# First loads, late loads and ScalarE's order in a transformer layer on eight cores

## What was changed

Three chunks of x and of panel 0 of wq are loaded as f32 by the hardware queues of SyncE and ScalarE, and cast by VectorE and ScalarE. The software queue starts when the first of them is there, and takes the other 13 chunks of x and of wq's panel 0 in four pieces of 3 or 4 chunks, where it took them one by one. Three loads of GpSimd behind the output product wait for all transposes of x1. ScalarE's x1 in place goes between other evictions. The last group's wait for ScalarE is split by half.

```diff
-    xt = dram("xt", [128, DC, T], F32, kind="ExternalInput")
+    xa_in = dram("xa_in", [128, DC, TO], F32, kind="ExternalInput")
+    xb_in = dram("xb_in", [128, DC, TO], F32, kind="ExternalInput")
...
+    s_sx = [sb(f"s_sx{c}", TO, F32, RA + 4 * KB * c) for c in range(CA)]
+    s_sw = [sb(f"s_sw{c}", 512, F32, RA + 16 * KB + 2 * KB * c) for c in range(CA)]
...
         def gpsimd_prog(e):
-            def chunk(c):
-                e.dma_start(xa[:, c, :], xt[:, c, 0:TO]).then_inc(d_fst[c], 16)
-                e.dma_start(ring[0][:, c, :], wq[0, :, c, :]).then_inc(d_fst[c], 16)
-
-            for c in range(CA):
-                chunk(c)
+            e.wait_ge(d_sx[0], 16)
             for n in range(1, NP):
                 e.dma_start(ring[n][:, 0:CA, :], wq[n, :, 0:CA, :]).then_inc(d_wa[n], 16)
-            for c in range(CA, DC):
-                chunk(c)
+            for k, (c0, c1) in enumerate(PIECES):
+                e.dma_start(xa[:, c0:c1, :], xa_in[:, c0:c1, :]).then_inc(d_w0[k], 16)
+                e.dma_start(ring[0][:, c0:c1, :], wq[0, :, c0:c1, :]).then_inc(d_w0[k], 16)
...
             e.wait_ge(p_o, 32)
+            for t in d_tx:
+                e.wait_ge(t, 8 * NS)
             e.dma_start(s_sd[:, :], sd[:, :]).then_inc(d_sd, 16)
             e.dma_start(s_su[1][:, :], su[:, GS * 128:2 * GS * 128]).then_inc(d_su[1], 16)
             e.dma_start(s_bdnl[:, :], bdnl[:, :]).then_inc(d_bdnl, 16)
...
         def sync_prog(e):
+            for c in range(CA):
+                e.dma_start(s_sx[c][:, :], xa_in[:, c, :]).then_inc(d_sx[c], 16)
...
         def tensor_prog(e):
             for c in range(CA):
-                e.wait_ge(d_fst[c], 32)
+                e.wait_ge(v_cx, c + 1)
+                e.wait_ge(a_cw, c + 1)
                 for i in range(8):
                     mm = q_product(0, i, c, 0, CA - 1)
...
             for k, (c0, c1) in enumerate(PIECES):
+                e.wait_ge(d_w0[k], 32)
                 if k < 3:
                     for c in range(c0, c1):
-                        e.wait_ge(d_fst[c], 32)
...
                 else:
-                    for c in range(c0, c1):
-                        e.wait_ge(d_fst[c], 32)
...
             def down_lora_in(g, m):
                 for b in range(2):
                     bank = bank_dn(m + b)
+                    if g == NG - 1:
+                        e.wait_ge(a_up, 16 * NG - 1 + b)
...
                 else:
-                    e.wait_ge(a_up, 16 * NG)
                     e.wait_ge(d_bdnl, 16)
                     down_lora_in(g, NM * g)
...
         def scalar_prog(e):
+            for c in range(CA):
+                e.dma_start(s_sw[c][:, :], wq[0, :, c, :]).then_inc(d_sw[c], 16)
...
+            for c in range(CA):
+                e.wait_ge(d_sw[c], 16)
+                e.activation(ring[0][:, c, :], s_sw[c][:, :], AF.Copy).then_inc(a_cw, 1)
...
             t1_evict(1)
+            for s in range(3):
+                x1_inplace(s)
             for u in range(4):
                 up_evict(u, 1)
-            for u in range(4, GS):
-                for b in range(2):
-                    up_evict(u, b)
-                    x1_inplace(2 * (u - 4) + b)
+            for s in range(3, 6):
+                x1_inplace(s)
+            for u in range(4, 6):
+                up_evict(u, 0)
+                up_evict(u, 1)
+            for s in range(6, NS):
+                x1_inplace(s)
+            for u in range(6, GS):
+                up_evict(u, 0)
+                up_evict(u, 1)
...
         def vector_prog(e):
+            for c in range(CA):
+                e.wait_ge(d_sx[c], 16)
+                e.tensor_copy(xa[:, c, :], s_sx[c][:, :]).then_inc(v_cx, 1)
...
+                    if g == 0:
+                        e.wait_ge(v_cx, CA)
+                        e.wait_ge(a_cw, CA)
                     e.tensor_add(qT[:, c, b * 512:b * 512 + 512], pb[g % 8][:, :],
                                  s_qp[g][:, :]).then_inc(v_q, 1)
```

More of the change, by code:

```diff
@@ L161, in build_program @@
             "d_cst", "d_adn", "d_xh", "d_res", "d_bob"))
-        d_fst = [S(f"d_fst{c}") for c in range(DC)]
+        d_sx = [S(f"d_sx{c}") for c in range(CA)]
+        d_sw = [S(f"d_sw{c}") for c in range(CA)]
+        d_w0 = [S(f"d_w0{k}") for k in range(len(PIECES))]
         d_wa = [S(f"d_wa{n}") for n in range(NP)]
@@ L179, in build_program @@
             "p_cq", "p_t1", "p_up", "p_ad", "p_dn"))
[L181 to L185, removed]
+        a_ld, a_cw, a_qa, a_ev, a_sd, a_t1, a_up, a_x1, a_n2 = (S(n) for n in (
+            "a_ld", "a_cw", "a_qa", "a_ev", "a_sd", "a_t1", "a_up", "a_x1", "a_n2"))
+        v_cst, v_cx, v_q, v_cacc, v_cq, v_mx, v_sm, v_nrm, v_bo = (S(n) for n in (
+            "v_cst", "v_cx", "v_q", "v_cacc", "v_cq", "v_mx", "v_sm", "v_nrm", "v_bo"))
         v_o, v_bn, v_ag, v_rs, v_x1, v_nm = (S(n) for n in (
@@ L220, in gpsimd_prog @@
                         e.dma_start(xb[:, 4 * k:4 * k + 4, :],
-                                    xt[:, 4 * k:4 * k + 4, TO:T]).then_inc(d_xh, 16)
+                                    xb_in[:, 4 * k:4 * k + 4, :]).then_inc(d_xh, 16)
             for n in range(NP):
@@ L907 @@
         in_maps.append({
-            "xt": np.ascontiguousarray(xp.reshape(T, DC, 128).transpose(2, 1, 0)),
+            "xa_in": np.ascontiguousarray(xp[0:TO].reshape(TO, DC, 128).transpose(2, 1, 0)),
+            "xb_in": np.ascontiguousarray(xp[TO:].reshape(TO, DC, 128).transpose(2, 1, 0)),
             "xn": panels(xp),
```

## The program it belongs to

```python
B, S, H = (4, 2048, 2048)          # feed forward width 8192, rank 16
qkv = jnp.einsum('bsh,oh->bso', x, w_qkv) + b_qkv
q, k, v = jnp.split(qkv, 3, axis=-1)
probs = jax.nn.softmax(jnp.einsum('bqh,bkh->bqk', q, k) / jnp.sqrt(H), axis=-1)
out = jnp.einsum('bsh,oh->bso', jnp.einsum('bqk,bkh->bqh', probs, v), w_out) + b_out
x = _layernorm(x + out)
w_up = dequant4bit(w_up_q, w_up_scale).T        # (q - 7.5) * scale of each block of 64
y1 = x @ w_up + b_up + x @ w_up_lora_a @ w_up_lora_b
x2 = jax.nn.relu(y1)
w_down = dequant4bit(w_down_q, w_down_scale).T
y2 = x2 @ w_down + b_down + x2 @ w_down_lora_a @ w_down_lora_b
x = _layernorm(x + y2)
```

## Baseline

| | |
|---|---|
| time, median of 3 runs | 1637.11 us (1634.35 to 1776.95) |
| profiled execution: its time, its span | 1637.18 us, 1635.6 us |
| spans of the 8 cores | 1624.7 to 1635.6 us |
| mean granted TensorE clock, cores 0 to 7 | 0.996, 0.993, 0.996, 0.993, 0.996, 0.993, 0.996, 0.994 |
| TensorE busy | 1596.0 us, 98% |
| VectorE, ScalarE busy | 670.4 us, 216.3 us |
| TensorE's waits: L322 for wq; L449 for s_x1T | 17.1 us; 10.2 us |
| TensorE's waits for ScalarE (L610): L502; L493 | 2.8 us; 1.1 us |

### Its profile

How to read it: one execution, slowest core, us unless ns; L and a number is a source line. 1 busy time by engine, 2 the same in 40 slices (tenths; PEclk the granted TensorE clock), 3 DMA queues, 4 the chain that set the end, 5 groups by cost and what they waited for, 6 DMA issues and landing times.

```text
span 1635.6 us, 18894 instructions; the slowest of 8 cores (1624.7 to 1635.6 us)
## 1 busy us (share of the span) xinstructions
PE 1596.0 (98%) x7504; PEld 713.8 (44%) x7504; DVE 670.4 (41%) x707; ACT 216.3 (13%) x357; POOL 69.3 (4%) x132
## 2 busy tenths in 40 slices
PE   7899999999999999979999999999999999999998
PEld 3344444444444444434444444444444444444443
DVE  0135002320300034716567555355455455554557
ACT  4001111221112200115011010010010110110112
POOL 6010000000101000000000000000000000000000
PEclk9999999999999999989999999999999999999999
DMA  9999634229544541663012021030020120110113
GB/s 140 163 151 167 110 57 78 39 42 279 78 78 73 82 80 36 103 110 97 14 32 65 14 58 39 14 84 26 22 69 20 29 69 13 52 39 13 33 52 155
DMA packets 71187, 117.63 MB, mean 72 GB/s; under 512 B 37568, under 2 KB 39616, under 8 KB 69824
## 3 DMA queue, kind: packets, MB, share of 16 engines
q0 software_dynamic: 19968, 55.55, 22.2%
q1 hardware_dynamic: 51136, 60.88, 13.7%
HBM read 155.18 MB, written 8.39 MB: 100 GB/s over the span
## 4 chain that ended last, share of the span: by engine, by line
PE 92%; DMA 4%; DVE 2%; POOL 1%; issue 1%; ACT 0%; DVEq 0%; ACTq 0%; SPq 0%; POOLq 0%
PE pb L502 27%; PE pb L461 26%; PE pb L316 20%; PE pb L402 7%; PE pb L439 5%; PE pb L322 5%; DMA s_ring<-wq 2%; DMA s_x1T<-s_x1b 2%; PE pb L477 1%; DVE s_x1b L818 1%; POOL s_xa L199 1%; POOL s_ring L200 0%; PE pb L493 0%; PE pb L506 0%; PE pb L449 0%
## 5 line engine op out<-in xcount | busy, mean ns | idle before, releaser
L502 PE MATMUL pb<-s_dw,s_x 128*128 128x512 bf16 x2048 | 451.5, 380 | 3.0 <-ACT s_x L610 2.8
L461 PE MATMUL pb<-s_x1T,s_uw 128*128 128x512 bf16 x2048 | 449.0, 379 | 0.0
L502 PEld LDWEIGHTS pb<-s_dw,s_x 128*128 128x128 bf16 x2048 | 200.0, 98 | 247.9 <-issue 9.6
L461 PEld LDWEIGHTS pb<-s_x1T,s_uw 128*128 128x128 bf16 x2048 | 197.8, 98 | 241.3 <-issue 7.2
L770 DVE TENSOR_TENSOR s_acc<-pb,s_acc 128x512 f32<-128x512 f32 x224 | 154.0, 691 | 193.4 <-PE pb L502 192.8
L698 DVE SCALAR_TENSOR_TENSOR s_uw<-s_uq,s_su 128x2048 bf16<-128x2048 int8 x64 | 146.5, 2288 | 181.1 <-PE pb L477 174.9
L610 ACT ACTIVATE s_x<-pb,s_bu 128x512 bf16<-128x512 f32 x128 | 81.4, 686 | 758.8 <-PE pb L477 713.7
L715 DVE SCALAR_TENSOR_TENSOR s_dw<-s_dq,s_sd 128x2048 bf16<-128x2048 int8 x64 | 145.9, 2284 | 6.7 <-DMA s_dq<-wd 6.7
L322 PE MATMUL pb<-s_xa,s_ring 128*128 128x512 bf16 x512 | 116.6, 391 | 17.2 <-DMA s_ring<-wq 17.1
L316 PE MATMUL pb<-s_qT,s_ring 128*128 128x512 bf16 x512 | 110.7, 379 | 0.0
L316 PE MATMUL pb<-s_pT,s_ring 128*128 128x512 bf16 x512 | 110.7, 379 | 0.0
(11 more groups left out here) (74 smaller groups left out, 522.6 us busy)
## 6 DMA issues: line engine op xcount, KB each, us to landing
s_uq<-wu SPq DMA_DIRECT2D x64, 256.0 KB, 2.7
s_dq<-wd SPq DMA_DIRECT2D x32, 512.0 KB, 3.9
s_ring<-wk POOLq DMA_DIRECT2D x16, 512.0 KB, 23.4
s_ring<-xn POOLq DMA_DIRECT2D x16, 512.0 KB, 12.9
s_acc<-xr SPq DMA_DIRECT2D x8, 1024.0 KB, 17.3
s_ring<-wv POOLq DMA_DIRECT2D x16, 512.0 KB, 13.2
s_ring<-wo POOLq DMA_DIRECT2D x16, 512.0 KB, 11.8
y<-s_acc SPq DMA_DIRECT2D x16, 512.0 KB, 3.2
```

Of the source, the lines that this page charges most:

```text
L461: mm = e.matmul(pb[g % 4][:, :], uw[u % 4][:, c, :], x1T[:, c, b * 512:b * 512 + 512], start=(c == 0), stop=(g % 4 == 3 and c == DC - 1))
L502: mm = e.matmul(pb[bank][:, :], x2[:, i, s * 128:(s + 1) * 128], dt[:, i, :], start=(i == 0), stop=(i == GS - 1 and g < NG - 1))
```

## Expected

TensorE, busy 98% of the span, was taken as the bound; 4 + 12.8 + 2.5 + 0.5 = 19.8 us of waits and low clock, taken as 18 us, gave 1619 us, range 1608 to 1633.

## Timing with the edit

The edit saved 1.2% of the run time.

The kernel after takes 1616.07 us (median of 4 runs, 1615.84 to 1616.21), the kernel before beside it 1634.35 us (median of 3, 1633.89 to 1637.11): 18.3 us less. The ratio is 0.9881 (95% interval 0.9869 to 0.9893), by which it is 19.4 us less, 17.5 to 21.4.

A forecast was written before the change was run, and what follows sets the result against it.

The forecast's parts named there:

- x1's transposes: Before the second half of t1: holding three late loads removes 10.2 us of TensorE wait and 2.6 us of low clock, 12.8 us.
- The held loads: Three late GpSimd loads: they feed work whose results TensorE wants only tens of us later.
- ScalarE's order: At the down product: 2.5 us of TensorE's 2.8 us wait for ScalarE go.
- the split wait: Last wait for ScalarE: splitting it into two gives 0.5 us.
- The head: Loads of x and wq at the kernel's start: 4 us, from 3 us earlier data and 1 us of clock.
- earlier data: Start of the kernel: hardware loads starting sooner and larger pieces with fewer, longer rows bring data 3 us earlier.
- The clock at the head: After the first stage's stand: a shorter stand raises the 0.95 clock, worth up to 2.7 us, of which 1 taken.
- The total: Whole kernel: 19.8 us on the slowest core's chain, taken as 18 us because other cores then set the end.
- The other side: Loads at the start: f32 chunks' extra 1.2 MB costs 7.5 us, with new waits and transposes slow by themselves; about 1646 us.

## Afterwards

### Why the prediction was right

The main cause is the holding back of three late loads. Before, 1280 KB of loads (s_sd, s_su, s_bdnl) were issued from 688.6 us on, while the last transposes of x1 were under way; a transpose then took up to 21.7 us to land, where 4.3 us is the median. TensorE stood up to 10.2 us in front of the second half of t1 (the low-rank product, first to read the transposes) and ran at 0.63 of its clock for 7 us behind that. Putting these loads back at once, alone, made the kernel after 10.5 us slower (1626.57 against 1616.07 us); holding them, alone, made the kernel before faster by 10.6 us of the 19.4 us that the ratio of the whole change gives.

- **x1's transposes: forecast 12.8 us.** The sum was 10.2 us of wait plus 0.37 x 7 us of low clock. With the loads held alone, the stretch from t1 to the first down product went from 79.8 to 66.8 us on the core that was slowest before: 13.0 us. The time of the kernel gained 10.6 us by it, since the cores do not wait alike (2.5 to 10.2 us before) and another one then ends last.
- **The mechanism: transposes and loads share the DMA engines.** With one load of 256 KB issued early the worst transpose landed after 7.8 to 9.4 us, with all three (1280 KB) after 17.0 to 20.6 us, with none after at most 6.2 us. So it goes with the bytes in flight, not with the mere presence of a load; all these loads came from GpSimd's software queue, and no run issues them from another one. The Trainium skill says, in "DMA: Bandwidth & Descriptors", section "Queues, rings and completion order", that each DMA engine goes round its queues packet by packet; the landings agree with such sharing, but no run here shows the order of packets.
- **The held loads cost nothing.** They were issued at 697 instead of 689 us, and VectorE stood 16.8 us for s_sd after (it stood 6.7 us at that place before), but the first down product, which needs what VectorE makes of it, came at 748.4 us without a wait.
- **ScalarE's order: forecast 2.5 us, and 0.5 us for the split wait.** This step was sized too small. The forecast took the wait alone and left out the clock behind it: the first 64 down products took 15.66 us before, at 0.83 over the 10 us behind the stand, and 13.98 us after. In the traces the order gave 2.9 us up to the first down product and 1.7 us of clock; the split wait gave 0.7 us (1.1 to 0.4). Together that is 5.3 us on the core, and 4.4 us by the ratios of the runs with and without it. One core before shows the price of the clock by itself: on core 1 the same stand of 2.81 us was followed by a clock of 1.00, and the 64 products took 13.97 us.
- **The head: forecast 4 us, 3 of them by earlier data.** Between the slowest cores the query product ended 3.4 us earlier; with the head's old loads put back the kernel took 1619.33 us, so the head is worth 3.3 us by the medians and 4.4 us by the ratios. The data did come 3 us earlier (53.46 against 56.44 us), but of the two reasons given, an early start and larger pieces, only the second carried it: with the larger pieces undone and the f32 start kept, the last piece was there at 54.0 to 57.0 us, as with the old loads (53.8 to 57.1), and the kernel took 1618.02 us. That the 3 us came out as said is in part luck.
- **The clock at the head: forecast 1 us.** Less came: on the slowest core the shorter stand of 3.77 us was still followed by a low clock. Over the 10 us behind the stand it was 0.74, where before it was 0.70: 0.4 us. On core 5, whose last stand is 1.62 us, it stayed at 1.00.
- **The total: forecast 18 us.** The sum on the slowest core's chain was 19.8 us and came to 21.5 us between the slowest spans: the transposes as forecast, ScalarE's part 2.3 us more, the head 0.6 us less. Of the 19.8 us the forecast took 18 for the kernel, since other cores would then end last; 18.3 us by the medians, 19.4 by the ratio, came. The forecast of 1619 us was counted from 1637.11 us; the kernel before beside the kernel after took 1634.35 us, and that start is most of what lies between 1619 and 1616.07 us.
- **The other side: bytes written twice.** The forecast named them as the strongest way to a slower kernel, at 7.5 us of about 9, the rest without a price. They did come, but early: up to 9 us core 0 moved 155 GB/s, where it was 76 before, and over the first 20 us the f32 start carried 1.2 MB more, about what f32 adds. By this estimate the early start and the added bytes cancel, and so neither shows at the end of the load phase; no run starts early without the added bytes, so the cause is argued and not shown. What the start did give is the first product: on the eight cores it started at 6.7 to 9.3 us, before at 8.3 to 10.6 us.

### What to carry to other kernels

A load that nobody needs soon can still set the time, when it is issued beside a transfer on the critical path: read the worst landing, not the median, and look at what was issued just then. A stand of TensorE can cost more than its length: here 2.8 us of wait cost 4.5 on seven cores of eight, because the clock fell behind it. When a load phase fills the DMA engines, count the bytes: an early start that also writes more of them gave nothing at the end of the phase, while larger pieces brought it from 55.2 to 52.9 us (median of the cores).

### What the runs showed of the hardware that was not expected

- A 32 KB load issued on a hardware queue behind three f32 chunks of 512 KB landed after 10.1 to 17.7 us; before the change, with no chunk in front of it, it took 2.5 to 3.2 us. Its place in the queue is not all of it: issued first on the software queue, with the same chunks in flight on the other queues, it still took 7.6 to 10.8 us. Removing the stand that followed moved the wait to the last piece and left the time at 1616.26 us.
- The clock after a stand is not a function of its length alone. In the kernel before, a stand of 2.81 us in front of the first down product was followed by a mean of 0.83 over 10 us on core 5 and by 1.00 on core 1:

```profile
767.00:777.00 10.00, 9.36 (x36) 3.98 (x37) 2.74 (x5) 4.93 (x4) 0.00 (x0) 0.83 0.10 27
```

```profile
764.00:774.00 10.00, 9.51 (x45) 4.35 (x46) 3.38 (x6) 4.78 (x4) 0.00 (x0) 1.00 0.10 27
```

- The granted clock in these traces is either full or half (0.50 from 712 to 720 us before, where products take 634 ns against 379), so that means such as 0.83 are mixtures of both. The Trainium skill gives, in "TensorE: Matmul & The Clock Gate", section "Part 1: The HAM clock gate", the same two levels for this gate, 1.2 and 2.4 GHz.
